# Constants on another DMA queue, x ahead of LoRA, and LoRA's second part in two

## The diff under test

On SyncE's queue cb and cf are issued behind the second x, and z behind the first expert's LoRA; all three were on ScalarE's queue. The third and fourth x go ahead of the first expert's LoRA. In the steps the load of xn is issued ahead of that of LoRA. The second part of la and lb, la's 1024 columns and then lb's 256, becomes two: lb's 256 columns and the first 512 of la, and later the other 512 of la; the folds wo 0 and wo 1 wait for the first of the two, and the fold wo 2 for the second. The first keep_warm has 16 matmuls instead of 18; that of 12 becomes 3, 5 and 6, the 5 behind the first scan and the 6 behind the second. GpSimd's first split_h waits for the join of the scans. In step 1 the spread of the maxima (spread_in, spread_coef, spread_e) stands ahead of the last two parts of the weights.

```diff
@@ -191,7 +191,14 @@
-        LORA = [(slice(0, D), slice(0, F)), (slice(D, D + F), slice(F, F + D))]
+        LORA = [[("la", slice(0, D)), ("lb", slice(0, F))],
+                [("lb", slice(F, F + D)), ("la", slice(D, D + F // 2))],
+                [("la", slice(D + F // 2, D + F))]]
+        NLORA = 5
+
+        def lora_count(n, g):
+
+            return NLORA * n + 2 * g
@@ -249,7 +256,7 @@
                 expert = sp.value_load(ids[0:1, ds(n + B, 1)], min_val=0, max_val=NEXP - 1)
-                need(sp, s["lora_done"], 4 * n)
+                need(sp, s["lora_done"], NLORA * n)
                 for raw, expert_d in ((la_raw, la_expert_d), (lb_raw, lb_expert_d)):
@@ -262,14 +269,17 @@
             load_xT(1)
+            sp.dma_start(cb[:, :], cb_d).then_inc(s["ld_cb"], 16)
+            sp.dma_start(cf[:, :], cf_d).then_inc(s["ld_cf"], 16)
             load_xn(0, 0)
                 sp.dma_start(raw[0:4 * RC, :], common_d).then_inc(s["ld_common"], 16)
-            load_lora(0)
             load_xT(2)
             load_xT(3)
+            load_lora(0)
+            sp.dma_start(z[:, :, :], z_d).then_inc(s["ld_z"], 16)
             load_wc(0, 0)
@@ -308,8 +318,8 @@
                 if left:
+                    load_xn(b + 2, slot)
                     load_lora(b + 2)
-                    load_xn(b + 2, slot)
                 if l3:
@@ -473,7 +483,9 @@
                 if i in (0, 2):
-                    pe.wait_ge(s["lora_done"], 4 * n + i + 2)
+                    pe.wait_ge(s["lora_done"], lora_count(n, i // 2) + 2)
+                elif i == 6:
+                    pe.wait_ge(s["lora_done"], lora_count(n, 2) + 1)
                 first = isinstance(n, int) and n == 0
@@ -546,13 +558,17 @@
             pe.wait_ge(s["warm_zero"], 1)
-            keep_warm(18)
+            keep_warm(16)
             pe.wait_ge(s["ld_w1"], 16)
             score(0)
-            keep_warm(12)
+            keep_warm(3)
+            pe.wait_ge(s["srow_step"], 1)
+            keep_warm(5)
+            pe.wait_ge(s["srow_step"], 2)
+            keep_warm(6)
             logits(0)
@@ -726,9 +742,9 @@
                     act.wait_ge(s["ld_lora"], 2 * 16 * (n + 1))
-                need(act, s["fold_mm"], NFOLD * n - 2 + 2 * g)
-                for i, cols in enumerate(LORA[g]):
-                    part, raw = ((la, la_raw), (lb, lb_raw))[i]
+                need(act, s["fold_mm"], NFOLD * n - (0 if g else 2))
+                for name, cols in LORA[g]:
+                    part, raw, i = (la, la_raw, 0) if name == "la" else (lb, lb_raw, 1)
                     act.activation(part[:, cols], raw[:, cols], ACT.Copy,
@@ -763,9 +779,6 @@
             act.dma_start(types_i[:, :], types_d).then_inc(s["ld_types"], 16)
-            act.dma_start(cb[:, :], cb_d).then_inc(s["ld_cb"], 16)
-            act.dma_start(cf[:, :], cf_d).then_inc(s["ld_cf"], 16)
-            act.dma_start(z[:, :, :], z_d).then_inc(s["ld_z"], 16)
             act.wait_ge(s["warm_zero"], 1)
@@ -782,6 +795,7 @@
             round_lora(0, 1)
+            round_lora(0, 2)
             split_w(0, 0)
@@ -808,6 +822,9 @@
                     relu_hidden(b, 2)
+                if isinstance(b, int) and b == 1:
+                    spread_coef(1)
+                    spread_e(n)
                 split_w(b, 6)
@@ -815,9 +832,6 @@
                     return
-                if isinstance(b, int) and b == 1:
-                    spread_coef(1)
-                    spread_e(n)
                 if not first:
@@ -828,6 +842,7 @@
                 relu_hidden(b, 4)
+                round_lora(n, 2)
                 split_w(n, 0)
@@ -1009,11 +1024,13 @@
-            def split_lora(n, g):
-
-                for i, cols in enumerate(LORA[g]):
-                    part, raw = ((la, la_raw), (lb, lb_raw))[i]
-                    v.wait_ge(s["lora_hi_done"], 4 * n + 2 * g + i + 1)
+            def split_lora(n, g, places=(0, 1)):
+
+                for at, (name, cols) in enumerate(LORA[g]):
+                    if at not in places:
+                        continue
+                    part, raw, i = (la, la_raw, 0) if name == "la" else (lb, lb_raw, 1)
+                    v.wait_ge(s["lora_hi_done"], lora_count(n, g) + at + 1)
                     v.scalar_tensor_tensor(out=part[:, cols], in0=raw[:, cols], scalar=cf[:, CF_LO + i:CF_LO + i + 1],
@@ -1124,6 +1141,7 @@
             split_lora(0, 1)
+            split_lora(0, 2)
             split_x2(0, (0,))
@@ -1146,6 +1164,8 @@
                     split_lora(n, 0)
+                if second:
+                    spread_in(1)
                 add_w(b, 6)
@@ -1160,8 +1180,6 @@
                     scan_before(1)
-                if second:
-                    spread_in(1)
                 split_hidden(b, 2)
@@ -1178,6 +1196,7 @@
                 add_w(n, 3)
+                split_lora(n, 2)
                 if first:
@@ -1280,6 +1299,7 @@
             pool.wait_ge(s["sel_f_done"], 4)
+            pool.wait_ge(s["rowmax_done"], 1)
             split_h(0)
             add_residual(0)
```

## The program it belongs to

```python
def _L0(hidden, W1, b1, v, types):          # masked pooling
    scores = einsum('bsa,a->bs', tanh(einsum('bsd,da->bsa', hidden, W1) + b1), v)
    # mask by type: l <= j, l >= j or l != j
    p = softmax(where(mask, scores[:, None, :], NEG_INF), axis=-1)
    return einsum('bjl,bld->bjd', p, hidden) / cnt[..., None]

def _L1(x, cat, W, b):                      # one of 31 matrices for each sample
    return einsum('bti,bio->bto', x, W[cat]) + b[cat][:, None, :]

def _L2(x, expert, wi, wo, ...):            # 256 -> 1024 -> 256, ranks 16 + 16
    h = x wi^T + 2 (x A_common^T) B_common^T + 2 (x A_e^T) B_e^T
    h = relu(h)
    return h wo^T + 2 (h A'_common^T) B'_common^T + 2 (h A'_e^T) B'_e^T

def _L3(y, zX, zY, zR):                     # reaction and diffusion
    return zX * lap_x(y) + zY * lap_y(y) + zR * y * (1 - y)

x = x + _L0(x, ...); x = x + _L1(x, ...); x = x + _L2(x, ...); x = x + _L3(x, ...)
```

## Baseline

| what | value |
| --- | --- |
| median of 3 runs (lowest, highest) | 291.69 us (291.45, 292.18) |
| profiled execution, its span | 293.73 us, 291.9 us |
| busy share TensorE, VectorE, ScalarE, GpSimd | 96%, 78%, 59%, 65% |
| mean granted TensorE clock | 0.986 |
| granted clock 12.3 to 17.0 us | 1.00 |
| granted clock 17.0 to 19.0 us | 0.69 |
| granted clock 19.0 to 21.6 us | 0.50 |
| granted clock 21.6 to 25.4 us | 0.60 |
| granted clock 25.4 to 280.0 us | 1.00 |
| TensorE busy from 145 to 180 us | 34.65 of 35.00 us |
| TensorE idle 6.67 to 7.84 us | 1.17 us, until the second x lands |
| first scan starts | 12.28 us |
| TensorE idle 15.12 to 16.98 us | 1.86 us, until the join of the scans ends |
| first hidden matmul of step 0 starts | 39.57 us |
| first expert's la_raw: issue, first ScalarE instruction on la | 7.04 us, 23.80 us |

### Profiler output for the unedited kernel

The page is one execution under the profiler, slowest core; times in us unless marked ns, Lnnn a source line. Parts: engine busy times, 40 slices in busy tenths (PEclk is TensorE's granted clock), DMA queues, the critical chain, the costliest instruction groups (busy, mean ns, idle before and its releaser), DMA issues.

```text
span 291.9 us, 4999 instructions
## 1 busy us (share of the span) xinstructions
PE 279.8 (96%) x1365; PEld 214.6 (74%) x1365; DVE 228.1 (78%) x357; ACT 171.3 (59%) x300; POOL 190.3 (65%) x159
## 2 busy tenths in 40 slices
PE   7979999999999999999999999999999999999995
PEld 2435567888767877788778878787888878888762
DVE  1757957989969797879798787979797979875565
ACT  2227487755595577665775569366855776455212
POOL 1313365666889945994599639983799459935802
PEclk9978999999999999999999999999999999999999
DMA  7999560060213222151206131603232230012012
GB/s 222 225 297 394 171 145 1 6 157 0 74 36 93 71 94 89 31 133 73 81 29 162 38 108 36 152 10 108 72 89 72 82 98 0 0 75 72 0 72 74
DMA packets 15687, 27.32 MB, mean 94 GB/s; under 512 B 4676, under 2 KB 9284, under 8 KB 15414
## 3 DMA queue, kind: packets, MB, share of 16 engines
q1 hardware_dynamic: 14804, 26.82, 31.8%
q10 hardware_dynamic: 866, 0.29, 0.4%
HBM read 19.23 MB, written 4.19 MB: 80 GB/s over the span
## 4 chain that ended last, share of the span: by engine, by line
PE 78%; DVE 8%; issue 5%; ACT 4%; DMA 3%; ACTq 1%; DVEq 0%
PE rb L334 9%; PE rb L336 9%; PE rb L335 9%; PE ob L334 8%; PE ob L335 8%; PE ob L336 8%; PE xb L334 4%; PE xb L335 4%; PE xb L336 4%; PE tb L491 3%; DMA cb<-cb_dram 3%; PE tb L457 2%; PE tb L486 2%; DVE lb L1017 2%; PE xb L406 1%
## 5 line engine op out<-in xcount | busy, mean ns | idle before, releaser
L1046 DVE SCALAR_TENSOR_TENSOR hid_lo<-rb,hid_hi 128x512 fp32r<-128x512 f32 x64 | 43.9, 685 | 31.3 <-ACT hid_hi L738 30.9
L738 ACT ACTIVATE hid_hi<-rb 128x512 fp32r<-128x512 f32 x64 | 38.0, 594 | 45.2 <-PE rb L336 44.7
L1227 POOL TENSOR_TENSOR wo_lo<-w_sum,wo_hi 128x512 fp32r<-128x512 f32 x32 | 41.0, 1303 | 30.9 <-ACT wo_hi L745 30.9
L1227 POOL TENSOR_TENSOR wi_lo<-w_sum,wi_hi 128x512 fp32r<-128x512 f32 x32 | 42.1, 1338 | 28.6 <-ACT wi_hi L745 28.5
L334 PE MATMUL ob<-hid_hi,wo_hi 128*128 128x512 f32 x128 | 52.0, 406 | 0.4
L334 PE MATMUL rb<-x_hi,wi_hi 128*128 128x512 f32 x128 | 50.9, 398 | 0.0
L335 PE MATMUL ob<-hid_lo,wo_hi 128*128 128x512 f32 x128 | 50.2, 392 | 0.0
L336 PE MATMUL ob<-hid_hi,wo_lo 128*128 128x512 f32 x128 | 50.0, 391 | 0.0
L336 PE MATMUL rb<-x_hi,wi_lo 128*128 128x512 f32 x128 | 49.9, 390 | 0.0
L335 PE MATMUL rb<-x_lo,wi_hi 128*128 128x512 f32 x128 | 49.9, 390 | 0.0
L334 PEld LDWEIGHTS ob<-hid_hi,wo_hi 128*128 128x128 f32 x128 | 24.1, 188 | 6.6 <-issue 2.0
(11 more groups left out here) (169 smaller groups left out, 563.5 us busy)
## 6 DMA issues: line engine op xcount, KB each, us to landing
scratch<-xT_dram SPq DMA_DIRECT2D x8, 512.0 KB, 9.4
xn<-xn_dram SPq DMA_DIRECT2D x8, 512.0 KB, 5.4
out_dram<-scratch SPq DMA_DIRECT2D x7, 512.0 KB, 2.6
x_next<-x SPq DMA_DIRECT2D x14, 224.0 KB, 2.5
la_raw<-la_expert_dram SPq DMA_DIRECT2D x8, 320.0 KB, 4.0
lb_raw<-lb_expert_dram SPq DMA_DIRECT2D x8, 320.0 KB, 4.8
wc_raw<-wc_dram SPq DMA_DIRECT2D x8, 256.0 KB, 2.6
wi<-wi_dram SPq DMA_DIRECT2D x1, 1024.0 KB, 13.4
```

Of the source, the lines that this page charges most:

```text
L738: act.activation(hid_hi[:, k % 2, :], rb[k % 2][:, :], ACT.Relu).then_inc(s["hid_hi_done"], 1)
L1046: v.scalar_tensor_tensor(out=hid_lo[:, k % 2, :], in0=rb[k % 2][:, :], scalar=0.0, in1=hid_hi[:, k % 2, :].bitcast(F32), op0=ALU.max, op1= ...
L1227: pool.tensor_tensor(wfold(FOLDS[i], "lo"), w_sum[:, i % WS, :], wfold(FOLDS[i], "hi").bitcast(F32), ALU.subtract).then_inc(s["w_lo_done"], 1)
```

## On the chip

Run time went up by 0.8%.

| what | before | changed |
| --- | --- | --- |
| median of 20 runs | 292.26 us | 295.06 us |
| lowest, highest | 290.42, 294.73 us | 292.22, 300.3 us |
| profiled execution, its span | 293.73, 291.9 us | 294.37, 292.6 us |
| first hidden matmul of step 0 | 39.50 us | 39.45 us |
| from the end of step 0 to the end of step 6 | 187.90 us | 188.70 us |

The changed kernel is slower: its time is 1.008 of that before, with a 95% interval of 1.0056 to 1.0104. Both belong in the account: the steps show their difference in every profile, the start only partly in this one.

The account below looks back on a forecast made before the run. Bounds: the start's chain over DMA, VectorE, TensorE and ScalarE to the first sample, and TensorE itself in the steps. 291.69 - 2.2 (start) - 2.0 (lb wait) - 0.5 (e) + 0.3 (further instructions) = 287.3 us, expected 285.5 to 289.7.

Parts of the forecast that it names:

- the loads in another order: Start: issuing the loads in another order takes nothing from the gain; the expert's LoRA, behind 1 MB of x, is read only at 24 us.
- The gain of the start: Chain to the first sample: earlier cb, the join of the scans and a kept clock give 2.7 us, 2.2 kept.
- late transfers could eat a gain: Start: of 2.7 us only 2.2 kept, since wi and wc land at 22 to 24 us and VectorE is dense.
- The split of LoRA's second part: Steps, ahead of the wo folds: short lb part first and half of la remove 2.0 of TensorE's 2.2 us wait.
- the further instructions: ScalarE and VectorE: the change's added instructions cost perhaps 0.3 us.
- The wait for e: Steps: TensorE waits 0.7 us once for e; spread_in moved ahead of two sums removes most of it, 0.5 us.
- The rival of the prediction: Before projection: sixteen warm matmuls let the clock fall, costing some 2 us; late transfers eat the rest, 292.8 us; slower 0.03.

## Looking back

### Why the prediction was wrong

The forecast was 287.3 us, a gain of 1.5%; the kernel became 0.8% slower, in medians of 292.26 and 295.06 us.

**Main cause.** The first expert's LoRA was issued behind 1 MB of x (the third and fourth). With that one exchange undone and everything else of the change kept, the ratio to the kernel before fell from 1.008 (1.0056 to 1.0104) to 1.001 (0.9983 to 1.0037); with the constants' queue undone instead it stayed at 1.0082, and the new start put alone into the kernel before gave 1.0089. Five profiles have x ahead of LoRA. In four of them lb (LoRA's second matrix, the last to land) lands at 20.3 to 25.0 us (the fifth is its kernel's slowest execution, and there it is 26.8 us), and where it landed at 24.1 and 25.0 us ScalarE waited 3.8 and 4.2 us for it. With LoRA ahead it landed at 18.6 and 18.8 us. In the kernel before nobody felt that time, since ScalarE came to la (the first matrix) only at 23.80 us.

**The step that failed: the loads in another order were said to take nothing, since the expert's LoRA is read only at 24 us.** The 24 us were read from the old timeline, while the same text moved that timeline forward by 2.7 us. With the shorter chain ScalarE is at la at 20.4 us, and the slack of 5.0 us (18.8 to 23.8 us) turned into none in the profile of the changed kernel (lb lands at 20.3 us), and into a wait of 4.22 us in that of the changed kernel without the split. A slack has to be read against the new times of both sides. The time of landing was not questioned either: 1 MB more ahead of a load was taken for a fixed small delay, and the landing came out anywhere between 1.5 and 6.2 us later.

**The gain of the start was sized on one untypical execution, and wrongly kept.** In the profiles it was there: the mask constants, the join of the scans without GpSimd beside it (0.69 instead of 1.50 us) and the clock kept at 1.00 through the scans brought the carry matmuls from 21.66 to 18.62 us, 3.0 us against 2.7 forecast. Idle time of 1.86 us ahead of the logits preceded the fall to 0.50 before, and with matmuls in that gap the clock did not fall. But the profiled execution of the kernel before had a mean clock of 0.986 and took 293.73 us. Of 43 other executions of it whose clock is on record, 30 had 0.992 to 1.000 with a median of 292.9 us, and only 13 had 0.986 to 0.988 with a median of 294.4 us. So most executions lost less to the clock than the forecast meant to win back, and the forecast took the gain off the median. Even with LoRA ahead of x again the kernel is 0.3 us above the one before; since the steps cost 0.8 us of that, the new start is worth about 0.5 us in a typical execution, an estimate from these two numbers, and not 2.2.

**What ate the lead in the changed kernel.** In its own profile all 3.0 us were given back at the third projection. The sixth x lands at 29.7 us; before, it was needed only at 31.17 us. TensorE waits 1.7 us, and with the clock at 0.56 from 30 to 32 us the projection takes 3.35 instead of 1.94 us. ScalarE did not wait for lb in this profile. With LoRA ahead the projection started at nearly the same time, 29.50 us, but the clock stayed at 1.00 and it took 1.94 us. The ratio of 1.008 is 2.3 us and the steps account for 0.8 of them, so the start of a typical execution ends about 1.5 us later than before; that is worked out, not seen in one profile. Whether it is mostly the wait for lb or mostly the low clock in a typical execution stays open. The prediction knew that late transfers could eat a gain, and put that at 0.5 us.

**The split of LoRA's second part: 2.0 us of gain forecast, 0.7 us of loss measured.** The waits of TensorE ahead of the folds into wo did go, from 2.2 to 0.6 us. But the sum counted the wait removed and priced the further instructions at 0.3 us in all. Without the split the changed kernel's steps 1 to 6 took 188.00 us, with it 188.70. Two things were missed. First, VectorE is nearly full between the fold and layer 1 (in step 4 of the kernel before it idled 0.9 of the 8.2 us from 184.3 to 192.5 us), so a piece taken from ahead of the fold and put behind it (1.43 us there) delays the second pair of x1n, the input of layer 1, by 1.0 us and with it the transposes, its low part x1_lo and layer 1. TensorE lost little by it in most steps; 0.44 us of the loss is in step 6, where it came to layer 1 and stood idle for 0.34 us. Second, the duration of a piece goes with its neighbour and not with its columns: lb's 256 columns took 678 ns at the end of the old part, beside GpSimd's products for wc, and 1890 ns at its head, beside a GpSimd instruction of 1.89 us on x. la's 1024 columns at that place had ended 1.08 us behind that instruction, lb's 256 end 0.28 us behind it. The time beside GpSimd is paid by whichever part comes first, so splitting brought the fold only 0.3 us forward in step 4. The Trainium skill, page SBUF — State Buffer, section "Who interferes with whom", says that a VectorE instruction with two SBUF inputs contends with a GpSimd instruction that reads SBUF. The traces agree: la and lb have two SBUF inputs and stretch, the w_sum additions, with one input in PSUM, take 0.68 us in both kernels.

**The load of xn ahead of LoRA was taken for neutral and was necessary.** With the split and the old order of these two loads the kernel took 308.8 us, 1.053 of before: LoRA's load waits for the third piece, xn stood behind it, and ScalarE waited 3.4 to 3.9 us for xn in the steps. A queue that waits in order hands each wait to all that is behind it.

**The wait for e.** 0.5 us was forecast for the earlier spread of the maxima. The wait left the list, and the step in which it stood took 33.06 us before, 32.96 with the whole change, and 33.11 with the change but no split; the earlier spread has no gain of its own that these runs show.

**The rival of the prediction had the right sign and the wrong place.** It put the fall of the clock ahead of the first projection, from two warm matmuls fewer. That did not happen: in the profile of the changed kernel the projection starts at 7.27 us without a wait and the clock stays at 1.00 until 25.4 us; in the five other profiles with the new start TensorE waited 0.6 to 1.0 us there and the clock from 7.8 to 12.3 us was 1.00. Where the clock fell in these profiles, it fell behind later waits, after 22 us.

### What to carry to other kernels

When a change shortens a chain, list every transfer that the chain reads with its landing and its new time of need, and do so before counting the gain: here 5.0 us of slack became a wait of up to 4.2 us as the need moved up and the load moved back. Before taking a loss seen in one profile off the median, see whether the profiled execution is a typical one. Cutting an instruction so that its first part is ready earlier pays only if the engine has room for the rest behind it; price each piece by what runs beside it at its new place. And before a wait on a queue is made later, look at what stands behind it on that queue.

### What the hardware showed unexpectedly

- With the DMA engines busy all the time the rate at one time of the start differed widely. With LoRA ahead of x it was 371 and 386 GB/s from 18 to 20 us and 416 and 414 GB/s from 20 to 22 us (the kernel before, and the changed one with LoRA ahead). With x ahead it was 151 to 223 GB/s and 139 to 416 GB/s; the 223 and 416 are the changed kernel's own. One order of issue of these loads gave landings of lb at 20.3, 21.9 and 25.0 us in three profiles. LoRA's loads write 64 partitions each (0 to 63 the common part, 64 to 127 the expert's), x 128. The Trainium skill, page SBUF — State Buffer, section "Door 1: The DMA port swizzle (why `[64,N]` ≈ `[32,N]`)", says that partitions 0 to 63 reach only 8 of 16 ports, and 64 to 127 the other 8, with 196 GB/s measured for 1 MiB on partitions 0 to 63 and 328 GB/s for 128 partitions. The low rates here are of that size, the high ones above it; no run isolates it, and why the slow stretch lasts longer in some executions stays open.
- One VectorE instruction on 128x256 values took 678 ns or 1890 ns, by its place in the step alone.
- After waits of 1.7 and 3.0 us that go back to transfers TensorE's granted clock fell to 0.56 and 0.50; the eight matmuls of the projection behind the first of them took 3.35 instead of 1.94 us. With LoRA ahead of x, waits of 1.5 and 1.2 us ahead of two projections left it at 1.00.
